# Layer 0's recurrence: two of its four exact sweeps get float16 operands, and the expert products that fill TensorE are shared out anew

**Profiler page.** One profiled execution on the slowest core, in us unless ns is written; L12 is line 12 of the kernel. 1 busy time (PEld: TensorE's weight loads), 2 busy tenths in 40 slices (PEclk: granted clock), 3 DMA queues, 4 the chain that ended last, 5 costly groups with the idle time before them and its releaser, 6 DMA issues. The chain is left out here.

```text
span 488.7 us, 8491 instructions; the slowest of 8 cores (478.7 to 488.7 us)
## 1 busy us (share of the span) xinstructions
PE 415.9 (85%) x2816; PEld 265.1 (54%) x2819; DVE 327.4 (67%) x889; ACT 312.2 (64%) x725; POOL 180.4 (37%) x194
## 2 busy tenths in 40 slices
PE   4979678897999898989548868999999678999994
PEld 2658234343666665666224544456666426777772
DVE  4597494668577676767774545688882438888873
ACT  5498856465464636464723657399992658898882
POOL 3238323030230706043183001627400148787830
PEclk9696898899999898999968888989999988888886
DMA  7755480000000000000056722754000036000000
GB/s 195 216 174 180 170 233 0 2 0 2 0 1 1 1 1 0 1 1 1 0 152 157 230 115 67 166 116 81 9 3 0 23 91 145 4 1 1 2 2 23
DMA packets 15025, 31.39 MB, mean 64 GB/s; under 512 B 4884, under 2 KB 9316, under 8 KB 14180
## 3 DMA queue, kind: packets, MB, share of 16 engines
q1 hardware_dynamic: 14980, 30.82, 23.0%
HBM read 28.84 MB, written 1.97 MB: 63 GB/s over the span
## 5 line engine op out<-in xcount | busy, mean ns | idle before, releaser
L1681 ACT ACTIVATE l_sc<-l_sc,l_nmax 128x512 f32<-128x512 f32 (+3 forms) x128 | 81.3, 639 | 15.0 <-DVE l_nmax L1746 14.6
L1746 DVE CUSTOM_DVE_ANT_0 l_sc<-bank,l_gb 128x512 f32<-128x512 f32 (+3 forms) x128 | 72.3, 586 | 15.7 <-PE bank L1621 15.1
L1628 PE MATMUL bank<-ident,l_sc 128*128 128x128 f32 x416 | 74.7, 300 | 4.3 <-ACT l_sc L1681 3.2
L1628 PEld LDWEIGHTS bank<-ident,l_sc 128*128 128x128 f32 x416 | 55.5, 152 | 23.5 <-ACT l_sc L1681 14.6
L1714 POOL TENSOR_TENSOR l_gb<-l_position_bias,l_gate 128x512 f32<-128x512 f32 x56 | 58.6, 1064 | 15.0 <-DVE l_nmax L1746 15.0
L1621 PE MATMUL bank<-k_stack,q_stack 96*128 96x512 bf16 (+3 forms) x128 | 46.7, 375 | 1.2 <-DMA k_stack<-l_parts_dram_k 1.2
L869 POOL TENSOR_TENSOR l_lda_upto<-l_upto,l_lda 128x512 f32<-128x512 f32 x16 | 16.1, 1041 | 78.5 <-DVE l_lda L1009 78.5
L1608 DVE COPY l_PT<-bank 128x512 f32<-128x512 f32 (+3 forms) x64 | 37.6, 588 | 3.8 <-PE bank L1628 3.3
L689 PE MATMUL bank<-l_xe,l_position_bias 128*128 128x512 f32 x64 | 34.8, 672 | 3.4 <-PEq L43 3.4
L1638 PE MATMUL bank<-l_PT,l_vm 128*32 128x128 f32 x832 | 32.5, 297 | 0.9 <-DVE l_PT L1608 0.9
L1606 ACT ACTIVATE l_PT<-bank 128x512 f32<-128x512 f32 (+3 forms) x64 | 32.1, 501 | 0.0
(11 more groups left out here) (392 smaller groups left out, 925.3 us busy)
## 6 DMA issues: line engine op xcount, KB each, us to landing
l_position_bias<-l_bias_rows_dram SPq DMA_DIRECT2D x16, 448.0 KB, 6.4
l_position_bias<-in_w SPq DMA_DIRECT2D x2, 2048.0 KB
l_xe<-moe_pick SPq DMA_DIRECT2D x1, 2048.0 KB, 11.3
l_position_bias<-moe_coef SPq DMA_DIRECT2D x1, 2048.0 KB, 11.9
l_share<-l_share_dram SPq DMA_DIRECT2D x4, 512.0 KB, 6.4
q_stack<-l_parts_dram_q SPq DMA_DIRECT2D x2, 864.0 KB
k_stack<-l_parts_dram_k SPq DMA_DIRECT2D x6, 288.0 KB
l_parts_dram_q<-l_parts SPq DMA_DIRECT2D x6, 128.0 KB, 1.8
```

The costliest lines, as they stand in the source:

```text
L1628: last = pe.transpose(ps[TURN_BANKS[n % NTURN]][:, j * P:(j + 1) * P], sc[:, n % RING_TILES, j * P:(j + 1) * P], mem["ident"][:, :])
L1681: act.activation(sc[:, n % RING_TILES, 0:k], sc[:, n % RING_TILES, 0:k], ACT.Exp, scale=-1.0, bias=nmax[:, n:n + 1], accum_out=rsum[:, i, ...
L1746: dve.tensor_tensor_reduce(sc[:, n % RING_TILES, 0:k], mem["ps"][SCORE_BANKS[n % NBUF]][:, 0:k], b, 1.0, 3e38, ALU.add, ALU.min, nmax[:, n ...
```

**Starting point.**

| what | value |
|---|---|
| median of 3 runs | 485.99 us (483.65 to 487.7) |
| profiled execution | 490.48 us; span of its slowest core (core 6) 488.7 us |
| spans of the cores | 478.7 to 488.7 us |
| PE busy | 415.9 us (85%) |
| DVE, ACT, POOL busy | 327.4, 312.2, 180.4 us |

**Task.**

```python
B, L = (16, 64)                      # L0 mixer: 16 sequences of 64 steps, D_MODEL 128, D_SSM 256, 4 heads of 64, state 128
def step(carry, inp):
    state, y_prev = carry
    xBC_t, dt_t, z_t = inp
    xBC = silu(xBC_t + y_prev @ W_rxbc.T)
    dtr = silu(dt_t + y_prev @ W_rdt.T)
    x_t, Bv, Cv = xBC[:, :D_SSM], xBC[:, D_SSM:D_SSM + D_STATE], xBC[:, D_SSM + D_STATE:]
    dt = softplus(dtr + dt_bias)
    dA = exp(dt * A)
    state = state * dA[:, :, None, None] + dt[:, :, None, None] * x_h[:, :, :, None] * B_hn[:, :, None, :]
    y = (state * C_hn[:, :, None, :]).sum(-1) + D_param[None, :, None] * x_h
    g = y.reshape(B, D_SSM) * silu(z_t)
    yn = g * rsqrt(mean(g * g, axis=-1, keepdims=True) + EPS) * norm_w
    return ((state, yn), yn @ W_out.T)
_, out = jax.lax.scan(step, (state0, y0), xs)
...
# L0 feed-forward: 8 experts, D 128, F 512: affinity to centroids picks one expert per token; its output is
# w2[e] @ relu(w1[e] @ layernorm(x) + b1[e]) + b2[e], scaled by a sigmoid of the affinity
...
```

**Patch.** Sweeps 3 and 4 use a third set of buffers, `mid`: float16 views of the same memory for the operands of the sweep's products, the bfloat16 copies of the constant weights and of `t1`, and the exact sweeps' form of feeding back. In them the normalised output is also limited to plus or minus 16 by one more VectorE instruction per half, between the scaling and the subtraction of `Y`. Sweeps 5 and 6 stay float32. The table of the fill gets a new place, `small`, right behind the products with `after` and `ones`, and new numbers: units per sweep 13, 15, 16, 6, 6, 6, 6 become 13, 13, 13, 11, 11, 4, 3.

```diff
--- before.py
+++ after.py
@@ -88,7 +88,8 @@
 HN = CK * NHM
 BT_COLS = (CK - 1) * P
 START_SWEEPS = 3
-SWEEPS = 4
+MID_SWEEPS = 2
+SWEEPS = 2
 W_PARTS = 3
 SETTLED = 2.0 ** -12
 
@@ -97,6 +98,9 @@
 START_BUFFERS = ("lda_rep", "act", "bT", "GM", "lda_upto", "dtx", "dtxe", "S", "t1")
 START_WEIGHTS = ("lda", "upto", "after", "ident", "ones")
 BF16 = mybir.dt.bfloat16
+F16 = mybir.dt.float16
+MID_BUFFERS = tuple(k for k in START_BUFFERS if k != "t1")
+Y_LIMIT = 16.0
 
 
 def layer0(nc, mem, A, x1, xn, f, pb, bias_dram, prepared, later):
@@ -124,7 +128,9 @@
             S=sb("S", [P, CK - 1, DI]), E=sb("E", [P, 2, TOK]), t1=sb("t1", [P, 2, TOK]), g=sb("g", [P, 2, TOK]), rs=sb("rs", [P, TOK]),
             lda_rep=sb("lda_rep", [P, HN - NHM, HF]), small=sb("small", [P, 2 * CK * NHM]), **{k: sb(k, [P, CK * NHM]) for k in ("dtr", "dt_w", "dt_abs", "dt", "lda", "dt_end")})
         m["ident"], m["ones"] = mem["ident"], mem["ones"]
-        start = dict(m, low=True, **{k: sb("start_" + k, list(m[k].shape), BF16) for k in START_WEIGHTS}, **{k: halved(m[k]) for k in START_BUFFERS})
+        start = dict(m, low=True, **{k: sb("start_" + k, list(m[k].shape), BF16) for k in START_WEIGHTS}, **{k: halved(m[k], BF16) for k in START_BUFFERS})
+        mid = dict(m, mid=True, lda=sb("mid_lda", list(m["lda"].shape), F16), t1=start["t1"], **{k: start[k] for k in START_WEIGHTS[1:]},
+                   **{k: halved(m[k], F16) for k in MID_BUFFERS})
         flag, worst = sb("flag", [1, 1], mybir.dt.int32), sb("worst", [P, 1])
         mix = mixture_memory(sb, pb[:, :, :].rearrange("p h c -> p (h c)"), mem, A, xn, gff)
         mix["coef_dram"] = nc.dram_tensor("moe_coef", (NE, TOK), F32, kind="Internal").ap()
@@ -146,7 +152,7 @@
                 setup_stage(nc, mem, A, x0, m, start, mix, f, prepare, bias_dram, prepared, w_in, w_dt, raw, conv_w, conv_b, vec, w_out, w_raw, wdt_raw)
 
             out = dict(worst=worst, flag=flag, w_out=w_out, x0=x0, x1=x1, xn=xn, gate=gff, scaled=mix["sq"])
-            recurrence(nc, mem, [start] * START_SWEEPS + [m] * SWEEPS, out, mix, prepared["experts_loaded"], routed, later)
+            recurrence(nc, mem, [start] * START_SWEEPS + [mid] * MID_SWEEPS + [m] * SWEEPS, out, mix, prepared["experts_loaded"], routed, later)
         settled = nc.values_load(flag[0:1, 0:1], min_val=0, max_val=1)
         with nc.If(settled < 1):
             nc.all_engine_barrier()
@@ -159,11 +165,11 @@
         nc.end_all_ifs()
 
 
-def halved(t):
+def halved(t, dt):
 
     dims = [f"d{n}" for n in range(len(t.shape) - 1)]
     flat = t[tuple(slice(None) for _ in t.shape)].rearrange(f"p {' '.join(dims)} -> p ({' '.join(dims)})")
-    half = flat[:, 0:int(np.prod(t.shape[1:])) // 2].bitcast(mybir.dt.bfloat16)
+    half = flat[:, 0:int(np.prod(t.shape[1:])) // 2].bitcast(dt)
     return half.rearrange(f"p ({' '.join(dims)}) -> p {' '.join(dims)}", **dict(zip(dims[:-1], t.shape[1:-1])))
 
 
@@ -566,10 +572,10 @@
 UNITS = ALL_UPS + NE * FT
 
 
-FILL = {0: dict(head=2, mid=2, cross=1, own=4, tail=4), 1: dict(fed=1, head=4, mid=2, cross=2, own=3, tail=3), 2: dict(fed=1, head=5, mid=2, cross=2, own=2, tail=4),
-        3: dict(fed=1, head=2, mid=1, own=1, tail=1), 4: dict(fed=1, head=2, mid=1, own=1, tail=1), 5: dict(fed=1, head=2, mid=1, own=1, tail=1),
-        6: dict(fed=1, head=2, mid=1, own=1, tail=1)}
-PLACES = ("fed", "head", "mid", "cross", "own", "tail")
+FILL = {0: dict(head=2, mid=2, cross=1, own=4, tail=4), 1: dict(fed=1, head=2, small=2, mid=2, cross=1, own=3, tail=2), 2: dict(fed=1, head=2, small=2, mid=2, cross=1, own=3, tail=2),
+        3: dict(fed=1, head=2, small=1, mid=2, cross=1, own=2, tail=2), 4: dict(fed=1, head=2, small=1, mid=2, cross=1, own=2, tail=2),
+        5: dict(fed=1, head=1, mid=1, own=1), 6: dict(fed=1, head=1, mid=1)}
+PLACES = ("fed", "head", "small", "mid", "cross", "own", "tail")
 
 
 def units(k, place):
@@ -606,7 +612,7 @@
                  s_done=3, skip_done=2, intra_mm=2, inter_mm=2, t_mul=2, t_add=2, g_done=2, sq_done=2, ms_mm=2, ln_done=2, rs_done=2, y_done=2, fed_back=2, y_kept=2)
 EXACT = ("dt_sum", "y_done", "y_kept")
 FED_BACK = ("dt_mm", "pre_mm", "dt_pre", "pre_done")
-MIXED = ("up_mm", "h_done", "down_mm", "weighted", "summed")
+MIXED = ("bounded", "up_mm", "h_done", "down_mm", "weighted", "summed")
 ENDING = ("diff", "worst_done", "worst_mm", "out_mm", "gated", "gate_done", "scaled", "flag_done", *NORM)
 NORM_BANKS = (2, 3, 4, 5)
 OUT_BANKS = (6, 7)
@@ -624,6 +630,13 @@
 
     def is_low(k):
         return "low" in sweeps[k]
+
+    def is_mid(k):
+        return "mid" in sweeps[k]
+
+    def bounded(k, i):
+
+        return 2 * sum(is_mid(q) for q in range(k)) + i
 
     def count(name, k, i):
 
@@ -711,7 +724,7 @@
 
                 def turn(to, a):
 
-                    if is_low(k):
+                    if is_low(k) or is_mid(k):
                         return pe.matmul(to, a, m["ident"][:, :], start=True, stop=True)
                     return pe.transpose(to, a, m["ident"][:, :])
 
@@ -743,6 +756,7 @@
                 need(pe, "lda_done", k, 1)
                 pe.matmul(small_bank[:, 0:HN], m["after"][:, :], lda[:, :], start=True, stop=True)
                 pe.matmul(small_bank[:, HN:2 * HN], m["ones"][:, :], lda[:, :], start=True, stop=True).then_inc(s["small_mm"], 1)
+                fill(k, "small")
 
                 def log_decays(c):
                     need(pe, "upto_done", k, c + 1)
@@ -913,6 +927,7 @@
                     if fed:
                         need(act, "pre_done", k, n + 1)
                     act.activation(av[:, p, :], (av if fed and is_low(k) else m["pin"])[:, p, :], ACT.Silu).then_inc(s["act_done"], 1)
+                filled(k, "small")
                 act.preload_act_table_set("natural_log_exp_and_others")
                 need(act, "small_moved", k, 1)
                 act.activation(small[:, :], small[:, :], ACT.Exp).then_inc(s["small_done"], 1)
@@ -1078,6 +1093,9 @@
                     else:
                         dve.tensor_tensor(g[:, :, cols], g[:, :, cols], scale, ALU.mult).then_inc(s["y_done"], 1)
                         need(dve, "y_done", k, q + 1)
+                        if is_mid(k):
+                            dve.tensor_scalar(g[:, :, cols], g[:, :, cols], Y_LIMIT, -Y_LIMIT, ALU.min, ALU.max).then_inc(s["bounded"], 1)
+                            dve.wait_ge(s["bounded"], bounded(k, q + 1))
                         need(dve, "y_kept", k, 0)
                         if k < LAST:
                             dve.tensor_tensor(m["Yb"][:, :, after], g[:, :, cols], m["Y"][:, :, cols], ALU.subtract).then_inc(s["fed_back"], 1)
```

**Outcome.** The changed kernel takes 21,422.25 us (median of 10 runs, 21,410.98 to 22,164.95) where the one before takes 489.71 us in its 10 runs: a ratio of 44.05, interval 43.86 to 44.24. What grew is above all the number of sweeps.

A forecast was written before the change was run, and what follows sets the result against it. No engine was taken as full; each sweep is a chain through TensorE, ScalarE and VectorE. Sweeps 1, 2, 3, 4, 6 at minus 1.4, minus 2.3, plus 2.2, plus 3.2, minus 0.8 sum to plus 0.9: 487 us, range 479 to 492.

The forecast's parts named there:

- the strongest way to a slower end: Whole kernel: TensorE's new pauses lower its granted clock, 0.94 in sweep 4 before, and the kernel takes 492 us.
- the weighing of expert 1: Sweep 3's tail: unit 48 needs it, TensorE stands until about 2.8 us after the gating; second scaling 3 us later.
- sweep 4's tail: End of sweep 4: the late weighing of sweep 3's tail repeats with expert 6, for 2.2 us.
- GpSimd's sum of experts 0 and 1: Sweep 4: early weighing of expert 3 needs it, so dtxe starts near 168.1; about 4.4 us, 3.7 of it counted.
- Sweep 3: Its total: float16 operands minus 1.5, clamp plus 0.7, late weighing in the tail plus 3.0, together plus 2.2 us.
- Sweep 1: Sweeps 1 and 2 lose five fill units; cross and tail ones lie on the chain: minus 1.4 and minus 2.3 us.
- Sweep 4: Its total: float16 minus 3.4, clamp plus 0.7, tail's weighing plus 2.2, wait for GpSimd's sum plus 3.7: plus 3.2 us.
- its two waits: Sweep 4: the tail's late weighing of expert 6, plus 2.2 us, and GpSimd's late first sum, plus 3.7 us.
- float16's gain: Sweep 4: float16 operands alone bring it from 27.9 to about 24.5 us, minus 3.4; the clamp adds 0.7.
- Sweep 6: It loses its own and tail fill units: minus 0.8 us.
- The clamp: End of each float16 sweep, 3 and 4: the limiting instruction adds 0.7 us.
- the prediction's terms for float16 and the clamp: Sweeps 3 and 4: float16 operands minus 1.5 and minus 3.4 us, the clamp plus 0.7 in each.

**Why the prediction was wrong: the number of sweeps is a result, not a constant.**

**The main cause.** The forecast was 487 us (479 to 492), the result is 21,422. It summed seven sweeps, because the kernel before runs seven, and had no term for the branch behind them. A flag behind the last sweep asks whether it still differs from the one before by more than 2^-12. With sweeps 3 and 4 in float16, only two exact sweeps are left, and these are the pair that the flag compares. On all eight cores they differ by more, and the kernel runs its whole fallback: 510 more sweeps of 41.0 us, together 20,930 of the 21,422 us (21,422.25 less the 491.6 us of the next sentence). With the bound set to 2^-8 and nothing else changed, the kernel took 491.6 us (ratio to before 1.0067, interval 0.9986 to 1.0148), a time inside the forecast's range. With the new order of the expert products alone and the sweeps left in float32, no further sweep ran: 496.18 us. So the cause is what the change does to the arithmetic of sweeps 3 and 4, through the flag, and not the new order of the experts. The step that failed is the silent one in front of the sum: that the same sweeps run. Even "the strongest way to a slower end" named the clock, at 492 us, and not the data-dependent loop whose price could be had from the diff and the rows: 510 times a sweep's 28 us, at least 14,000 us.

**How large the remainder was.** With the bound at 2^-9, two cores ran further sweeps and six did not. The remainder was thus 8 to 16 times the bound on two cores and 1 to 8 times on six. With one float16 sweep and three exact ones six cores settled at 2^-12 and two still did not; with two float16 sweeps and three exact ones all eight did, for 28 us more (515.05 against 486.91). These two kernels both have three exact sweeps behind the last float16 one, and the second has only one float16 sweep more, so on the two worst cores the remainder can hardly be put down to the last rounding alone: the number of sweeps in all counts as well. The kernel before had four exact sweeps after three bfloat16 ones; turning the first of the four into float16, with the new order of the experts, puts two cores over the bound. How near to the bound the kernel before itself ends, and so how the remainder divides between float16 and what seven sweeps leave in any case, was not measured.

**What is excluded.** The changed sweeps multiply float16 operands with bfloat16 constants in one product. The Trainium skill, FP8 and Floating Point Precision, TensorE Precision Notes, says that both formats are widened to the same internal one before the product. The runs agree as far as they go: the two exact sweeps behind the float16 ones differ by no more than 2^-8 on every core, which products wrong by whole units would hardly have allowed. That is argued, not shown. Which part of the changed arithmetic leaves the remainder stays open: the float16 operands, the squares, which the change also rounds to bfloat16 ahead of the mean, or the limit of 16. None was tried alone. The limit is the least likely, as a value divided by the root mean square of the 256 values it is one of cannot be larger than 16.

**The straight part: the waits were read rightly.** The prediction found three places where the new table of the expert products makes one engine wait, and each is in the trace: TensorE stands 3.59 us in the tail of sweep 3 for the weighing of expert 1, 3.68 us in sweep 4's tail, and VectorE 5.83 us in sweep 4 for GpSimd's sum of experts 0 and 1. For that last one the forecast put the first `dtxe` product at 12.8 us into sweep 4, where it had been at 10.3; it came at 12.7. Sweep 3 was forecast at plus 2.2 us. With the changed sweeps and the bound at 2^-8 it is plus 2.35 as a mean of the eight cores (28.62 against 26.27), and its parts fit as well: float16 with its clamp, in the old table, made it 0.9 us shorter where 0.8 was forecast, and the new table 3.2 us longer where 3.0 was.

**The straight part: sizes that were off.** The sum over sweeps 1 to 6 was forecast at plus 0.9 us and is plus 0.9 (162.03 against 161.17, means of eight cores). That is luck, as its terms miss and cancel. Sweep 1 gained 3.8 us and sweep 2 2.7, where 1.4 and 2.3 were forecast. Sweep 4 was forecast at plus 3.2 us and is plus 5.1: the new table cost 5.6 us where 5.9 were forecast for its two waits, so the term that failed is float16's gain, 0.5 us with the clamp where 2.7 were forecast. Sweep 5 was to stay and does (27.43 against 27.51). Sweep 6 was to gain 0.8 and gains nothing. The clamp was put at 0.7 us and takes 0.43, with 0.46 added to the chain.

**Where float16's own gain went.** With the old table of the fill and float16 in both sweeps, the kernel took 490.85 us, ratio 1.0058 (0.9984 to 1.0133). Sweeps 1 to 6 are 2.0 us shorter as a mean of the cores, where the prediction's terms for float16 and the clamp come to 3.5; the time of the slowest core shows none of it. The products shrink, TensorE waits more, and its granted clock in sweep 4 is 0.69 to 0.85 on the eight cores, where it was 0.94 or 1.00. The same 16 products that take 1.91 us take 3.60 at the lower level. The Trainium skill, TensorE: Matmul & The Clock Gate, What's actually happening, calls the throttled state the default which activity lifts; these rows agree. The cores of that one execution show what the clock took: sweeps 3 and 4 together lasted 50.0 us on the core with the highest clock (0.93 and 0.85), 52.7 to 53.1 on the six with 0.69 or 0.75 in sweep 4, and 54.2 on six cores of the kernel before. The forecast's terms give 50.7. So float16 brings what was forecast where the clock holds, and most of it is lost where it falls. That the clock is the cause and not only goes with it is argued from eight cores of one execution; no run held the clock and changed the format.

**What to carry to other kernels.**

A kernel that iterates and tests itself has a cliff: before any sum of durations, ask whether the change touches the values that a branch reads, find the price of the branch (here 510 rounds of 41 us against 28 us for one planned sweep), and give the branch a chance of its own. A lower precision in the last steps before a convergence test has to be paid for with more steps behind it, and one run with a relaxed bound tells a small remainder from broken values and shows the straight part's time at once. When products on an engine that waits for others are made shorter, read the granted clock of the stretch as well as its busy time, and on every core: one core's trace gave plus 4.1 us for sweeps 1 to 6 here (165.20 against 161.11), the eight cores with the same sweeps plus 0.9.

**What the runs showed of the hardware.**

- A product of a float16 and a bfloat16 operand gives sums good enough for the sweeps to come within 2^-8 of each other after two exact sweeps, and costs what two bfloat16 ones do: two of 128 x 512 in 0.59 us (at 133.38 in the changed kernel) against 0.60 us (at 112.00 in the one before).
- The clamp, one tensor against two constants, takes 0.43 us for 128 x 512 float32, while the product and the difference of two tensors beside it take 0.69 each. The Trainium skill, VectorE: DVE Perf Modes, Mode 2×_2P — use both read ports for one tensor, says that an operation with a single source may take both read ports; the row agrees in direction, at 1.6 times the speed.
- Over the 21 ms of the profiled execution the granted clock is 0.87 as a mean on every core, below the 0.93 to 1.00 of sweeps 2 to 6 of the kernel before. Each round of 41 us has a wait of TensorE of 5.42 us at its start that the straight sweeps lack; that this is the reason was not tested.
- Cores that run the same instructions in the same execution are granted different clocks: with float16 in sweeps 3 and 4 and the old table, sweep 4 had 0.69 on four cores, 0.75 on two, 0.82 and 0.85 on the others.
- Between the last instruction of one round of the loop (GpSimd's addition, ending at 21,115.54) and TensorE's first product of the next (21,117.00) lie 1.5 us.
